# Tile one-hots of the second sort and row one-hots of the attention gather made by ScalarE

**Profiler page.** How to read it: one execution, slowest core, us unless ns; L and a number is a source line. 1 busy time by engine, 2 the same in 40 slices (tenths; PEclk the granted TensorE clock), 3 DMA queues, 4 the chain that set the end, 5 groups by cost and what they waited for, 6 DMA issues and landing times.

```text
span 2982.4 us, 47591 instructions
## 1 busy us (share of the span) xinstructions
PE 2261.9 (76%) x12729; PEld 1525.7 (51%) x12730; DVE 1897.5 (64%) x4278; ACT 1049.0 (35%) x2084; POOL 1411.3 (47%) x1533
## 2 busy tenths in 40 slices
PE   0098977777767341999468886888888889999998
PEld 0043433333333241666356664566666567777776
DVE  3979988888888771444549997777777642212212
ACT  0076644444444210222366662111111133433433
POOL 1377757666766325000668885777777600000000
PEclk9999989999999755999765555988888899999999
DMA  2056014443333302211621111333333400000000
GB/s 64 0 231 225 1 30 155 136 127 92 97 93 93 49 21 107 63 60 62 189 75 46 48 46 43 102 104 103 102 103 102 91 1 9 0 9 9 0 9 8
DMA packets 119191, 216.50 MB, mean 73 GB/s; under 512 B 31051, under 2 KB 79841, under 8 KB 115681
## 3 DMA queue, kind: packets, MB, share of 16 engines
q0 software_dynamic: 51904, 123.31, 15.2%
q1 hardware_dynamic: 67232, 92.62, 9.3%
HBM read 160.58 MB, written 55.26 MB: 72 GB/s over the span
## 4 chain that ended last, share of the span: by engine, by line
PE 31%; POOL 24%; DVE 22%; issue 14%; DVEq 4%; DMA 3%; ACT 1%; SPq 1%; POOLq 0%; ACTq 0%
POOL arena L603 13%; PE banks L924 12%; PE banks L952 6%; DVE work L1561 5%; POOL arena L651 5%; DVE X L1682 4%; PE banks L877 4%; PE banks L862 3%; DVE work L1560 2%; POOL routed_nodes L636 2%; DVE work L1669 2%; POOL arena L661 2%; PE banks L766 1%; DVE work L1513 1%; POOL work L644 1%
## 5 line engine op out<-in xcount | busy, mean ns | idle before, releaser
L603 POOL DMA_INDIRECT work<-relation_table,idx x416 | 397.9, 957 | 190.3 <-issue 137.0
L779 PE MATMUL banks<-work 128*128 128x416 f16 x1624 | 356.8, 357 | 167.3 <-DVE work L1561 155.3
L603 POOL DMA_INDIRECT arena<-gat_table,idx x416 | 413.5, 994 | 146.0 <-issue 126.0
L1073 PE MATMUL banks<-arena 128*128 128x260 f32 x832 | 307.3, 496 | 85.7 <-DVE work L2086 84.0
L779 PEld LDWEIGHTS banks<-work 128*128 128x128 f16 x1624 | 125.9, 100 | 391.0 <-DVE work L1561 258.0
L1956 DVE SCALAR_TENSOR_TENSOR X<-banks,wf,X 128x256 f32 (+1 forms) x200 | 88.9, 480 | 350.0 <-PE banks L952 350.0
L1209 ACT ACTIVATE work<-iota_tile,early 128x416 f16<-128x416 f16 x280 | 177.4, 634 | 379.1 <-PE banks L779 369.0
L615 POOL DMA_INDIRECT sorted_edges<-early x224 | 225.8, 1008 | 178.1 <-DVE early L1537 107.6
L1561 DVE SCALAR_TENSOR_TENSOR work<-banks,early 128x256 f16<-128x256 f32 (+1 forms) x560 | 309.5, 592 | 0.7 <-PE banks L779 0.6
L1295 ACT ACTIVATE arena<-banks,bn_t,bn_s 128x320 f32<-128x320 f32 x320 | 196.3, 616 | 311.9 <-PE banks L924 311.7
L1073 PEld LDWEIGHTS banks<-arena 128*128 128x128 f32 x832 | 164.3, 230 | 198.1 <-DVE work L2086 131.1
(11 more groups left out here) (307 smaller groups left out, 3834.7 us busy)
## 6 DMA issues: line engine op xcount, KB each, us to landing
relation_table<-work SPq DMA_DIRECT2D x25, 1024.0 KB, 3.9
work<-column_rows SPq DMA_DIRECT2D x104, 128.0 KB, 2.9
arena<-in_L_ffn_W_dram SPq DMA_DIRECT2D x16, 512.0 KB, 4.7
routed_nodes<-work SPq DMA_DIRECT2D x29, 256.0 KB
work<-routed_nodes SPq DMA_DIRECT2D x58, 128.0 KB, 2.0
routed_outputs<-work SPq DMA_DIRECT2D x58, 128.0 KB, 1.7
work<-relation_table,idx POOLq DMA_INDIRECT x416, 2.8
arena<-gat_table,idx POOLq DMA_INDIRECT x416, 2.8
```

The source lines that it names most:

```text
L603: pool.indirect_dma_start(dest[c][u], None, table, bass.IndirectOffsetOnAxis(ap=idx[:, at:at + 1], axis=0)).then_inc(arrived[c], 16)
L779: mm = pe.matmul(bank[at + f][:, 0:T], slot_oh[u][:, f * P:(f + 1) * P], tile_oh[u], start=(first and u == 0), stop=(last and u == 3))
L1073: pe.matmul(bank[u][:, 0:AGG], S2[b][:, u, :], G2[b][:, u, :], start=True, stop=True).then_inc(acc2_mm[b], 1)
```

**Timings so far.**

| what | value |
|---|---|
| time, median of 3 runs | 2987.82 us (2985.67 to 2989.76) |
| the profiled execution, its own time / span of its trace | 2984.21 us / 2982.4 us |
| PE busy | 2261.9 us (76%) |
| DVE (VectorE) busy | 1897.5 us (64%) |
| ACT (ScalarE) busy | 1049.0 us (35%) |
| POOL (GpSimd) busy | 1411.3 us (47%) |
| L603 gathers of the edge loop / of attention, x416 each | mean 957 / 994 ns |
| L2043 row one-hots on VectorE, x104 | mean 684 ns |
| ScalarE, L1319: 128 columns from PSUM / L1263: 512 columns in SBUF | mean 277 / 629 ns |

**Computes.**

```python
edge_index = jnp.stack([src, dst])
x = x + rgcn(layernorm(x), weight, src, dst, edge_type_8, edge_weight)   # msg = h[src] * w, segment_sum by (relation, dst), block matmul
x = x + ffn0(layernorm(x))                                               # 8 experts, top 2
# attention: row, col = src, dst
h = (x @ W).reshape(n, NHEAD, OUT_F)
e = leaky_relu(hl[row] + hr[col], 0.2)
ee = jnp.exp(e - segment_max(e, row)[row])
att = ee / segment_sum(ee, row)[row]
x = x + segment_sum(att[:, :, None] * h[col], row)
x = x + ffn1(layernorm(x))                                               # 8 experts, all
```

**Change tried.** In the second sort ScalarE makes the tile one-hots 1, 2 and 3 (with a third buffer for |t - i|) and VectorE only number 0; the first sort stays as it was. In the attention loop VectorE's `targets` are removed: ScalarE makes each S2 by four activations (Abs, one for each edge tile, since the bias is per partition) and one activation (Relu) over all four, with a wait between on a new semaphore. The first three sets are made before the first copy of transposes; in the loop, each set is made between an exponential and the copy.

```diff
--- before.py
+++ after.py
@@ -224,7 +224,7 @@
         oh0 = 5312
         tile_oh = [wk(oh0 + u * 528, 208).bitcast(F16) for u in range(4)]
         slot_oh = [wk(oh0 + u * 528 + 208, NP * P // 2).bitcast(F16) for u in range(4)]
-        away = [wk(4480 + k * 208, 208).bitcast(F16) for k in range(2)]
+        away = [wk(4480 + k * 208, 208).bitcast(F16) for k in range(3)]
         zeros = wk(10560, 2 * T).bitcast(I32)
         G = [[wk(7424 + (b * UG + u) * D, D) for u in range(UG)] for b in range(BUF)]
         S = [wk(b * 512, 512).rearrange("p (u r) -> p u r", r=P) for b in range(BUF)]
@@ -397,6 +397,7 @@
         r_ready = sem("r_ready")
         g2_in = [sem(f"g2_in{b}") for b in range(BUF)]
         s2_ready = sem("s2_ready")
+        away_ok = sem("away_ok")
         st_tr = sem("st_tr")
         st_ok = [sem(f"st_ok{b}") for b in range(BUF)]
         re_mm = sem("re_mm")
@@ -773,8 +774,10 @@
             def sort_group(j, pieces, at, first=False, last=False):
                 for u in range(4):
                     pe.wait_ge(oh_ready, j * 4 + (u + 1))
-                    if u >= 2:
+                    if pieces == NP and u >= 2:
                         pe.wait_ge(toh_ok, j * 2 + (u - 1))
+                    if pieces == 2 and u >= 1:
+                        pe.wait_ge(toh_ok, j * 3 + (u - KG))
                     for f in range(pieces):
                         mm = pe.matmul(bank[at + f][:, 0:T], slot_oh[u][:, f * P:(f + 1) * P], tile_oh[u],
                                        start=(first and u == 0), stop=(last and u == 3))
@@ -1203,21 +1206,21 @@
             step = Steps(act, act_step)
             act.wait_ge(places_ok, 1)
 
-            def far_tiles(j, group, tiles):
-                for u in (2, 3):
+            def far_tiles(j, group, tiles, us):
+                for u in us:
                     act.wait_ge(oh_used[u], LEAD + group)
-                    step.done(act.activation(away[u - 2], iota_tile[:, :], ACT.Abs, scale=-1.0,
+                    step.done(act.activation(away[u - 1], iota_tile[:, :], ACT.Abs, scale=-1.0,
                                              bias=tiles[:, ds(j * 4 + u, 1)]))
                     step.settle()
-                    act.activation(tile_oh[u], away[u - 2], ACT.Relu, scale=-1.0, bias=ones[:, 0:1]).then_inc(toh_ok, 1)
+                    act.activation(tile_oh[u], away[u - 1], ACT.Relu, scale=-1.0, bias=ones[:, 0:1]).then_inc(toh_ok, 1)
 
             with act.Fori(0, KG) as j:
                 step.enter(j, 2)
-                far_tiles(j, j, tile0_f)
+                far_tiles(j, j, tile0_f, (2, 3))
             step.leave(KG)
             with act.Fori(0, EC // 4) as j:
-                step.enter(j, 2)
-                far_tiles(j, j + KG, tile_f)
+                step.enter(j, 3)
+                far_tiles(j, j + KG, tile_f, (1, 2, 3))
             step.leave(EC // 4)
             act.wait_ge(cols_step, 2)
             whole = T // P
@@ -1352,6 +1355,18 @@
             act.activation(pause[:, 1:2], eps_ln[:, 0:1], ACT.Exp)
             for b in range(2):
                 act.wait_ge(t_out[b], RB + 2 * stores[b])
+
+            def targets(i, b):
+                for u in range(UG):
+                    act.activation(S2[b][:, u, :], iota_p[:, :], ACT.Abs, scale=-1.0,
+                                   bias=loc1[:, ds(i * (BUF * UG) + (b * UG + u), 1)]).then_inc(away_ok, 1)
+                act.wait_ge(away_ok, i * (BUF * UG) + (b * UG + UG))
+                act.activation(S2[b][:, :, :], S2[b][:, :, :], ACT.Relu, scale=-1.0,
+                               bias=ones[:, 0:1]).then_inc(s2_ready, 1)
+
+            act.wait_ge(r_ready, 1)
+            for b in range(3):
+                targets(0, b)
             for b in range(3):
                 copy_turned(0, b)
             exponentials(0, 0)
@@ -1361,6 +1376,8 @@
                     if b < 3 or not last:
                         exponentials(i + (b + 1) // BUF, (b + 1) % BUF)
                     if b < 1 or not last:
+                        act.wait_ge(acc2_mm[(b - 1) % BUF], LEAD + i * UG + (UG if b else 0))
+                        targets(i + (b + 3) // BUF, (b + 3) % BUF)
                         copy_turned(i + (b + 3) // BUF, (b + 3) % BUF)
 
             with act.Fori(0, rounds4 - 1) as i:
@@ -1556,7 +1573,7 @@
                 for u in range(4):
                     c = j * 4 + u
                     dve.wait_ge(oh_used[u], LEAD + group)
-                    if u < 2:
+                    if u < (2 if pieces == NP else 1):
                         dve.tensor_scalar(tile_oh[u], iota_tile[:, :], tiles[:, ds(c, 1)], None, ALU.is_equal)
                     dve.scalar_tensor_tensor(out=slot_oh[u][:, 0:pieces * P].rearrange("p (f s) -> p f s", s=P),
                                              in0=slots_bank.unsqueeze(1).to_broadcast([P, pieces, P]),
@@ -2038,12 +2055,6 @@
             dve.wait_ge(acc_zero, 1)
 
 
-            def targets(i, b):
-
-                dve.tensor_tensor(S2[b], iota_p[:, :].unsqueeze(1).to_broadcast([P, UG, P]),
-                                  loc1[:, ds(i * (BUF * UG) + b * UG, UG)].unsqueeze(2).to_broadcast([P, UG, P]),
-                                  ALU.is_equal).then_inc(s2_ready, 1)
-
             def logit_steps(i, b):
 
                 re = bank[6 + b % 2][:, 0:UG * 2 * NH].rearrange("p (u h) -> p u h", h=2 * NH)
@@ -2089,8 +2100,6 @@
                 dve.load(regs[0:n], bucket_row[1][0:1, at])
                 return [dve.snap(r, min_val=0, max_val=NB - 1) for r in regs[0:n]]
 
-            for b in range(3):
-                targets(0, b)
             for part in logit_steps(0, 0):
                 part()
 
@@ -2105,10 +2114,6 @@
                             add_sum(i if b else i + (-1), (b - 1) % BUF, u, bs[b * UG + u])
                         if part:
                             part()
-                        if u == UG - 1 and (b < 1 or not last):
-
-                            dve.wait_ge(acc2_mm[(b - 1) % BUF], LEAD + i * UG + (UG if b else 0))
-                            targets(i + (b + 3) // BUF, (b + 3) % BUF)
 
             bs = sum_buckets(3 * UG, slice(0, 3 * UG))
             sum_round(0, [None] * UG + bs, True, False)
```

**Outcome.** Faster: a run takes 1.3% less time than it did.

The changed kernel takes 2945.55 us (2944.48 to 2949.97) against 2987.59 us (2985.67 to 2989.76) for the kernel before on the same chip: ratio 0.9867, 95% interval 0.9856 to 0.9879, and 42 us less by the two medians. One execution of a variant further down took 3750.42 us at a granted TensorE clock of 0.564, where its others show about 0.85, and is left out of its time.

A forecast was written before the change was run, and what follows sets the result against it. The prediction took VectorE to bound the edge loop and GpSimd's 416 gathers the attention loop. Its terms: 2987.8 - 23 (edge loop) - 19 (held gathers) + 4 (attention's start) = 2950 us, range 2936 to 2976.

The forecast's parts named there:

- The edge loop is bound by VectorE and gives 23 us: Edge loop, second sort: VectorE loses one tile one-hot, 0.23 to 0.33 us a group over 98 groups; 23 us taken.
- ScalarE can carry a third tile one-hot: Edge loop: ScalarE's share grows from two pairs to three, 3.8 us in a group of 4.9, each tile free ahead.
- Attention is bound by the gathers, and the SBUF operation beside them holds some: Attention loop: 416 GpSimd gathers set the time; without VectorE's SBUF operation the mean falls 0.994 to 0.947 us, 19 us counted.
- The start of attention costs 4 us: Attention's start: ScalarE makes three sets before its first copy, near 1.9 us each against VectorE's 0.68, adding about 4 us.
- The rival, that ScalarE's targets set attention's pace: Attention loop: ScalarE's chain at 5.9 us a group instead of 5.2 costs 73 us, giving 3038 us; slower 0.09.
- the 4.0 us of the prediction: Attention loop: ScalarE's estimated time, 4.0 of the 5.0 us a group, given as why the slower outcome was unlikely.

**Why the prediction was right, and which of its terms held only in one order.**

The main cause in two parts: VectorE's group in the edge loop became 0.24 us shorter in a loop that VectorE paces, which gave 21.7 us; and in attention the gathers, which pace that loop, are no longer held by a VectorE operation that reads both inputs from SBUF, which gave 19 us, less 4 us for a later start. Together the kernel went from 2987.6 to 2945.6 us; the two loops account for 37.2 us of that, and the place of the rest is not known. The prediction of 2950 us had both mechanisms. What it held wrongly was that a term can be priced by itself, and in the small term of the start two of its pieces were too short.

**The edge loop is bound by VectorE and gives 23 us.** Right. For the tile one-hot that VectorE no longer makes, the prediction took the 0.23 us from its start to the start of the next operation, not its 0.325 us of duration. The group's median went from 5.10 to 4.86 us, and the loop from 570.7 to 549.0 us. With VectorE still making that one-hot into unread memory, and ScalarE making the one that is used, the loop took 572.9 us. Had the full duration counted, 98 groups would have given 32 us. The Trainium skill, page "VectorE: DVE Perf Modes", section "The DRAIN you can't avoid", says that the next operation waits until the pipeline is empty, but that one that is not held starts earlier; the trace agrees with the latter, as the next one started 0.24 us after a one-hot of 0.33 us.

**ScalarE can carry a third tile one-hot.** Right: after the change its pairs take 3 x 1.27 = 3.8 us in a group of 4.86, and the edge loop's gathers wait less for TensorE (29.5 us in all against 53.3), not more. Between 600 and 900 us TensorE's weight loads waited 2.7 us for ScalarE's tile one-hots and 104.9 us for VectorE's slot one-hots. (That each tile is free most of a group ahead was read from rows which show only that ScalarE waits 110.5 us for TensorE to free them.)

**Attention is bound by the gathers, and the SBUF operation beside them holds some.** Right, and now shown. In the kernel before, 62 of 400 gathers lasted over 1.0 us, each beside the S2 operation (VectorE's comparison that makes the row one-hots), 19.2 us in all beyond 0.945 us; after, none. With an unread copy of that operation put back, and ScalarE making S2, the gathers' mean rose from 948 to 1019 ns and the loop from 542.8 to 572.7 us, while GpSimd's waits stayed the same. A smaller operation with both inputs in SBUF held 9 of the 20 gathers that began during it; the same with one input in PSUM held none of 18. The Trainium skill, page "SBUF — State Buffer", section "SBUF: two separate sides", says that a GpSimd instruction that reads SBUF and a VectorE operation with two SBUF inputs contend for one pair of ports, which the first to start keeps for its whole instruction. The trace agrees for gathers that begin at least 0.04 us into the operation. In the other direction it agrees only in part: in the kernel before, the 15 S2 operations that began 0.01 to 0.03 us after a gather took 694 to 711 ns, while the 43 that began later under a running gather took 676 to 685 ns, as those with no gather beside them. So a gather delays VectorE's operation at its own start and not for its whole duration; there the measurement decides.

**The start of attention costs 4 us.** Right. From the end of the setup (start of the last VectorE operation of it) to the first released gather there were 14.7 us before (1841.35 to 1856.07) and 18.7 after (1817.85 to 1836.58): ScalarE makes three sets, 5.8 us, before its first copy. The size came out by its total: a set took 1.9 us, as was said, but the pieces given for it, four passes of 277 ns at most and one of 629 ns, add up to 1.74 us. The four passes took 1.26 to 1.28 us together, and the fifth 0.72 us.

**The rival, that ScalarE's targets set attention's pace.** It did not come: after the change GpSimd waits for TensorE 23.8 us in all, 23.10 of them at the start, so in the loop TensorE holds no gather up. ScalarE was busy for 294 us of the attention loop, 2.8 us a group; the 4.0 us of the prediction had no working.

**What the prediction missed: the hold is no fixed price.** It took the 19 us as the cost of an operation. With the sort part alone, the attention loop, not edited, took 13.2 us more than before, as 89 instead of 62 gathers were held by the S2 operation, for 32.3 us in all instead of 19.2; that kernel came to 2973.9 us, 11 us under the one before, though its edge loop gained 20.6. With the attention part alone it was 14 us faster than before, so the parts alone give 25 us of the 42. The sum of the terms, 23 + 19 - 4, is right for the two together because after the change nothing is left to be held; for the sort part alone it was wrong by 12 us (11 measured, 23 forecast). Why the two engines fall otherwise beside each other once the loop starts 22 us earlier was not tried and stays open.

**What to carry to other kernels.**

Where GpSimd's gathers pace a loop, look for gathers of more than the usual length and for what VectorE runs as they begin; an operation with all its operands in SBUF is worth moving to ScalarE, or giving one operand from PSUM, even when VectorE has time for it. Count an operation that VectorE loses by the distance to the next start and not by its duration. And try the parts of a change both alone and together: where one part removes a contention, the other part alone may show less than it is worth.

**What the runs showed of the hardware.**

A gather instruction of GpSimd lasts 0.94 to 0.95 us when nothing holds it. In the attention loop it is held if a VectorE operation with two SBUF inputs (float32, 128x256 or 128x512) began at least 0.04 us ahead of it and still runs, with at least 0.2 us left: 240 gathers were held, in four kernels. It then ends 0.81 to 0.83 us after the operation, so the longest hold by an operation of 0.69 us was 0.52 us. If the operation began only 0.01 to 0.03 us ahead, the gather is not held (15 cases), and the operation itself takes 0.04 to 0.07 us longer. With one input in PSUM, operations of 0.42 and 1.21 us held none of 139 gathers. In the edge loop before, operations of 0.31 to 0.35 us with one tensor input, in SBUF, held 59 of 416 gathers for 3.9 us in all, so one SBUF input can be enough; in the changed kernel they held 45 for 3.1 us.
